# Stores of moved tiles, statistics and normalization put in other steps; transposes of P ahead of the next scores

**Profile.** The page is one execution under the profiler, slowest core; times in us unless marked ns, Lnnn a source line. Parts: engine busy times, 40 slices in busy tenths (PEclk is TensorE's granted clock), DMA queues, the critical chain, the costliest instruction groups (busy, mean ns, idle before and its releaser), DMA issues.

```text
span 4075.7 us, 65288 instructions
## 1 busy us (share of the span) xinstructions
PE 3943.4 (97%) x23168; PEld 3416.3 (84%) x23168; DVE 3053.7 (75%) x3920; ACT 2892.8 (71%) x4881; POOL 2912.8 (71%) x1867
## 2 busy tenths in 40 slices
PE   7999999999999999999999999999999999999997
PEld 5878888888888888888888888888888888888885
DVE  6877777777777777777777777777777777777774
ACT  5677777777777777777777777777777777777763
POOL 3677777777776776777777767777767777677763
PEclk9999999999999999999999999999999999999998
DMA  7778787787877777777787877878778787777785
GB/s 227 238 204 242 214 247 236 223 245 220 247 223 240 234 227 234 228 238 227 232 238 222 243 224 234 243 213 249 228 224 237 223 242 235 229 236 233 222 235 169
DMA packets 798868, 937.80 MB, mean 230 GB/s; under 512 B 62928, under 2 KB 596688, under 8 KB 798544
## 3 DMA queue, kind: packets, MB, share of 16 engines
q1 hardware_dynamic: 798544, 933.63, 76.7%
HBM read 521.81 MB, written 310.90 MB: 204 GB/s over the span
## 4 chain that ended last, share of the span: by engine, by line
PE 80%; DVE 7%; DMA 6%; SPq 3%; issue 1%; POOL 1%; ACT 1%; POOLq 0%; ACTq 0%
PE ps_f L638 28%; PE ps_o L730 21%; PE ps_s L709 20%; PE ps_t L693 9%; DMA x_t<-x 4%; DVE nmax L968 3%; SPq L466 2%; DVE prob L980 2%; DMA p_scr<-prob 1%; DVE pt_lo L974 1%; PE ps_o L683 1%; DVE bn L1025 1%; DMA pt_lo<-p_scr 1%; SPq L440 1%; SPq L441 1%
## 5 line engine op out<-in xcount | busy, mean ns | idle before, releaser
L968 DVE TENSOR_REDUCE nmax<-ps_s 128x1 f32<-128x1024 f32 x1024 | 1241.2, 1213 | 773.9 <-PE ps_s L709 771.2
L1225 POOL TENSOR_TENSOR pt_lo<-pt_lo,pt_hi 128x1024 fp32r<-128x1024 f32 x512 | 1233.0, 2408 | 543.3 <-ACT pt_hi L846 516.0
L833 ACT ACTIVATE prob<-ps_s,nmax 128x1024 f32<-128x1024 f32 x1024 | 1147.8, 1121 | 304.8 <-DVE nmax L968 272.6
L709 PE MATMUL ps_s<-K,Q 128*128 128x512 f32 x4096 | 1150.3, 403 | 36.0 <-DMA p_scr<-prob 30.6
L730 PE MATMUL ps_o<-pt_hi,V 128*128 128x256 f32 x4096 | 1044.1, 293 | 23.1 <-DVE U L997 9.7
L638 PE MATMUL ps_f<-h_hi,w_ring 128*128 128x512 f32 x3024 | 1014.0, 396 | 0.0
L730 PE MATMUL ps_o<-pt_lo,V 128*128 128x256 f32 x4096 | 1009.5, 284 | 0.0
L841 ACT CAST pt_hi<-ps_t 128x512 fp32r<-128x512 f32 x1024 | 552.3, 590 | 629.2 <-PE ps_t L693 627.3
L709 PEld LDWEIGHTS ps_s<-K,Q 128*128 128x128 f32 x4096 | 736.0, 190 | 174.4 <-issue 34.2
L730 PEld LDWEIGHTS ps_o<-pt_hi,V 128*128 128x128 f32 x4096 | 779.7, 190 | 86.5 <-DVE V L985 45.6
L730 PEld LDWEIGHTS ps_o<-pt_lo,V 128*128 128x128 f32 x4096 | 785.0, 192 | 2.7
(11 more groups left out here) (101 smaller groups left out, 3391.3 us busy)
## 6 DMA issues: line engine op xcount, KB each, us to landing
p_scr<-prob SPq DMA_DIRECT2D x2048, 128.0 KB, 2.9
pt_lo<-p_scr SPq DMA_DIRECT2D x512, 512.0 KB, 4.2
w_ring<-w_scr SPq DMA_DIRECT2D x251, 512.0 KB, 4.5
K<-K SPq DMA_DIRECT2D x256, 256.0 KB, 5.4
x_t<-x SPq DMA_DIRECT2D x64, 512.0 KB, 6.2
Q<-kq SPq DMA_DIRECT2D x256, 128.0 KB, 3.1
R<-r_scr SPq DMA_DIRECT2D x128, 256.0 KB, 4.1
res<-x SPq DMA_DIRECT2D x120, 256.0 KB, 3.7
```

The lines of the kernel that those rows point to most:

```text
L709: last = nc.tensor.matmul(ps_s[:, i % 2, half * HALF:(half + 1) * HALF], Q[:, par, hd, t * P128:(t + 1) * P128], keys, start=(hl == 0), st ...
L833: nc.scalar.activation(prob[:, home(i), :], ps_s[:, i % 2, :], ACT.Exp, bias=nmax[:, i % 2:i % 2 + 1], accum_out=rsum[:, par, i:i + 1]).th ...
L968: nc.vector.tensor_reduce(nmax[:, i % 2:i % 2 + 1], ps_s[:, i % 2, :], AX, ALU.max, negate=True).then_inc(max_done, 1)
L1225: nc.gpsimd.tensor_tensor(moved_half(pt_lo, half), moved_half(pt_lo, half).bitcast(fp32), moved_half(pt_hi, half).bitcast(fp32), ALU.subtr ...
```

**Old kernel.**

| | before |
|---|---|
| time, median of 3 (lowest to highest) | 4074.11 us (4072.78 to 4075.68) |
| profiled execution: time, span | 4077.44 us, 4075.7 us |
| busy: TensorE, its weight loads | 3943.4 us (97%), 3416.3 us (84%) |
| busy: VectorE, ScalarE, GpSimd | 3053.7 (75%), 2892.8 (71%), 2912.8 us (71%) |
| mean granted clock of TensorE; of 30 to 138 us; of 4020 us to the end | 0.987; 0.95; 0.78 |
| chain of waits: TensorE, VectorE, DMA | 80%, 7%, 6% of the span |
| VectorE idle for loads of `x_t` ahead of the statistics (L1025) | 99.5 us |
| normalization on VectorE (L1060), mean of one: `x_t`, `U`, `R` | 1033, 1354, 2260 ns |
| TensorE's waits from 138 to 4000 us, all releasers | 73.7 us |

**Computes.**

```python
h = group_norm(x, norm_w, norm_b)              # 32 groups of 16 channels x 1024 positions
qkv = einsum('nchw,oc->nohw', h, qkv_w) + qkv_b
q, k, v = split(qkv, 3)                        # each (16, 8, 64, 1024)
attn = softmax(einsum('nhds,nhdt->nhst', q, k) * 64 ** -0.5, axis=-1)
out = einsum('nhst,nhdt->nhds', attn, v)
out = einsum('nchw,oc->nohw', out, proj_w) + proj_b
return out + x
```

**Patch.** Five things differ. (1) SyncE issues the stores of both moved tiles of a group of four in the step with `i % 4 == 2`; the second was issued one step later. (2) The statistics of the next image's four tiles are taken in steps 3, 7, 11, 15 in place of 7, 9, 11, 13, and their loads issued in steps 0, 3, 6, 9 in place of 6, 8, 10, 12. (3) The last of the four tiles of x, in `R`, is normalized by ScalarE in step 42; it was by VectorE in step 41. (4) VectorE's normalization of the other three goes over the tile in its plain order, and not over every other element first. (5) In steps with `i % 4` of 0 or 1, TensorE transposes P of this step ahead of the scores of two steps on.

```diff
--- before.py
+++ after.py
@@ -56,9 +56,11 @@
 VT_SLOTS = [b + 7 + 2 * j for b in PAIR_START[1:] for j in range(PIECES)]
 PROJ_SLOTS = [25, 27, 41, 43, 57, 59, 61, 63]
 PROJ_SLOTS_LAST = [25, 27, 41, 43, 45, 47, 49, 51]
-STAT_SLOTS = [7, 9, 11, 13]
+STAT_SLOTS = [3, 7, 11, 15]
+STAT_LOADS = [0, 3, 6, 9]
 GN_MEAN_SLOT, GN_VAR_SLOT = 18, 28
-NORM_SLOTS = [31, 33, 35, 41]
+NORM_SLOTS = [31, 33, 35]
+LAST_NORM_SLOT = 42
 H_HI_AT = {40: (0,), 41: (1, 2), 43: (3,)}
 H_LO_AT = {41: (0, 1), 43: (2, 3)}
 X_SLOTS = {17: 2, 39: 3}
@@ -278,6 +280,7 @@
         gn_read = sem("gn_read")
         gn_done = sem("gn_done")
         h32_done = sem("h32_done")
+        last_h32_done = sem("last_h32_done")
         res_done = sem("res_done")
         w_lo_done = sem("w_lo_done")
         bias_done = sem("bias_done")
@@ -539,8 +542,9 @@
                 for q in range(PAIRS * TILES):
                     p, i = q // TILES, q % TILES
                     P = n * PAIRS + p
-                    if by_moves(i):
+                    if i % 4 == 2:
                         write_turned(P, i)
+                        write_turned(P, i + 1)
                     if not has_prev and (k := found(PREP_SLOTS, q)) is not None:
                         load_raw(WSTAGE + k)
                     if not has_prev and (k := found(PREP_SLOTS, q - 2)) is not None:
@@ -564,7 +568,7 @@
                     if (c := proj_at(q - 2, has_prev, has_next)) is not None:
                         store_res(n - 1, c)
                     if has_next:
-                        if (k := found(STAT_SLOTS, q + 1)) is not None:
+                        if (k := found(STAT_LOADS, q)) is not None:
                             load_stat(n + 1, k)
                         if q in X_SLOTS:
                             if X_SLOTS[q] == 3:
@@ -766,12 +770,12 @@
                     if i % 4 == 1 and (i > 1 or p > 0 or has_prev):
                         for odd in range(2):
                             pe.wait_ge(p_out[odd], turned_out(P, i - 4))
+                    if not by_moves(i):
+                        transpose_p(P, i)
                     if i + 2 < TILES:
                         scores(P, p % 2, i + 2)
                     elif p < PAIRS - 1 or has_next:
                         scores(P + 1, (p + 1) % 2, i + 2 - TILES)
-                    if not by_moves(i):
-                        transpose_p(P, i)
                     if i % 2 == 0:
                         back, g = product_at(i)
                         if back == 0 or p > 0 or has_prev:
@@ -876,8 +880,19 @@
                 act.wait_ge(mul_done, P + 1)
                 nc.scalar.copy(a_hi[:, p, :], U[:, p, :]).then_inc(a_hi_done, 1)
 
+            def last_h32_tile(m):
+
+                k = KT - 1
+                act.wait_ge(x_in[k], 16 * x_loads(m, k))
+                act.wait_ge(coef_step, COEF_STEPS * (m + 1))
+                nc.scalar.activation(x_home(k), x_home(k), ACT.Identity, bias=gn_c[:, k:k + 1], scale=gn_a[:, k:k + 1]
+                                     ).then_inc(last_h32_done, 1)
+
             def h_hi_tile(m, k):
-                act.wait_ge(h32_done, m * KT + k + 1)
+                if k == KT - 1:
+                    act.wait_ge(last_h32_done, m + 1)
+                else:
+                    act.wait_ge(h32_done, m * (KT - 1) + k + 1)
                 if k == 0 and not (isinstance(m, int) and m == 0):
                     act.wait_ge(qkv_done, m * PAIRS * CHUNKS)
                 nc.scalar.copy(h_hi[:, k, :], x_home(k)).then_inc(h_hi_done, 1)
@@ -895,6 +910,8 @@
             for b in range(3):
                 w_hi(b)
             for k in range(KT):
+                if k == KT - 1:
+                    last_h32_tile(0)
                 h_hi_tile(0, k)
             for b in range(3, WSTAGE):
                 w_hi(b)
@@ -940,6 +957,8 @@
                             moved_hi(P - 1, 3, half)
                     if (j := a_hi_at(q, has_prev, has_next)) is not None:
                         a_hi_pair(n * PAIRS + j, j % PAIRS)
+                    if has_next and q == LAST_NORM_SLOT:
+                        last_h32_tile(n + 1)
                     for k in H_HI_AT.get(q, ()) if has_next else ():
                         h_hi_tile(n + 1, k)
                     if not has_prev and (k := found(PREP_SLOTS, q - 1)) is not None:
@@ -1056,8 +1075,7 @@
                 if k == 0:
                     dve.wait_ge(coef_step, COEF_STEPS * (m + 1))
                 dve.wait_ge(x_in[k], 16 * x_loads(m, k))
-                every_other = x_home(k).rearrange("p (s e) -> p e s", e=2)
-                nc.vector.tensor_scalar(every_other, every_other, gn_a[:, k:k + 1], gn_c[:, k:k + 1],
+                nc.vector.tensor_scalar(x_home(k), x_home(k), gn_a[:, k:k + 1], gn_c[:, k:k + 1],
                                         ALU.mult, ALU.add).then_inc(h32_done, 1)
 
             def proj_out(m, c):
@@ -1093,7 +1111,8 @@
             for b in range(3):
                 w_lo(b)
             for k in range(KT):
-                h32_tile(0, k)
+                if k < KT - 1:
+                    h32_tile(0, k)
                 if k > 0:
                     h_lo_tile(0, k - 1)
             h_lo_tile(0, KT - 1)
```

**Estimate beforehand.** The prediction took TensorE, busy for 97% of the span, to bound the kernel. From 4074 us it took about 81 us of gain (53.5 + 36 - 8) and added 27 us for the order: 4020 us, range 3975 to 4070.

**Effect.** Run time went up by 5.0%.

The changed kernel took 4273.44 us (median of 4 runs, 4272.17 to 4273.91) against 4073.45 us; the ratio is 1.0496 (95% interval 1.0477 to 1.0515). It is slower by about 200 us.

The account below looks back on a forecast made before the run.

Parts of the forecast that it names:

- The step that failed: On TensorE's order: VectorE's next maximum delays the low part of P by 0.87 us, costing about 27 us.
- The cost that was priced: TensorE's next transposes wait for P's low part in their PSUM bank: 0.2 to 0.3 us, 8 per image, about 27 us.
- The gain of the other parts: TensorE's waits for stores and residual addition, 53.5 us, plus clock, 36, less delayed maximum, 8: about 81 us.
- TensorE's wait for the stores of moved tiles: Spread loads and an earlier store should take nearly all of its 27.2 us between 138 and 4000 us.
- The wait for the residual addition: TensorE's 26.3 us until the projection's PSUM bank is free; R's 2.39 us normalization ahead of the addition goes to ScalarE.
- the 8 us that the delayed maximum was to give back there: At the residual addition, the delayed maximum gives back some 0.5 us per image, 8 us of the gain.
- The clock: TensorE's mean granted clock of 0.987 loses 53 us; the ends hold 17, about 36 us go with the waits.
- the slow case: The new transpose wait is 0.4 us in all 16 places per image, 100 us, lowering the clock: 4095 us; slower: 0.11.

**Why the prediction was wrong.**

The forecast was 4020 us, faster; measured were 4273 us, slower by 4.96%. The main cause is the order of transposes and scores on TensorE in the steps with `i % 4 == 1`. With this order in those steps alone, beside the rest of the change, the kernel took 4221 us; with scores first everywhere it took 4014 us: 207 us.

**The step that failed** was the one on what the order costs. The prediction followed the scores' delay of 0.87 us only to the low part of P and from there to the next transposes, and priced it at 27 us. But VectorE takes its work in program order, and behind that maximum stand, in steps with `i % 4 == 1`, the turn of a moved tile, the low part of P, the addition of the last product and V's low part or the copy of the reciprocals. The next product of P and V overwrites `ps_o` and waits for the last of these. In the one step of the kernel before that was read in time, that chain ended at 2005.09 us, and the product began at 2005.14 us: 0.05 us of slack. In the changed kernel, where V's low part or the copy of the reciprocals comes last (188 places), the product waits 0.8 us on average, nearly all of the 0.87 us; where another reader does (63 places), 0.4 to 0.5 us. That is 178 us between 138 and 4200 us. Over the whole span these waits are 190 us with the new order in those steps alone and 22 us with scores first everywhere: 168 of the 207 us. The transposes' wait for the low part of P adds 19 us (22.4 against 3.0), and a mean granted clock of 0.993 in place of 0.996 about 13 us; the rest was not told apart.

The wait list of TensorE's multiplications in the kernel before hardly shows this chain, with 8.3 us for V. Its weight loads do: they already stood for V's low part in 123 places, 45.6 us, under multiplications that still ran.

VectorE's side bears the cause out: with its turn (1.15 us in the chain) moved behind the additions, TensorE's waits for V and U ahead of its products fell from 134 to 19 us and the time from 4273 to 4146 us. Other waits grew, above all the transposes', to 41 us for their bank and 26 us for ScalarE's exponential.

The Trainium skill, in "PSUM — Partial Sum Buffer" (Engine vs sequencer instructions), says that VectorE's queue is strictly first in, first out. The trace agrees: ScalarE's copy that the addition of a product needs was done at 2050.80 us, and the addition began at 2054.23 us, behind a maximum that had itself waited 1.69 us for its scores.

**The cost that was priced**, the transposes' wait for the low part of the tile before, was of the right kind and too small. In the changed kernel that low part ended at 2049.08 us, when the eight transposes had begun at 2048.62 us; they took 1.17 us in place of 1.04 us and began about 0.1 us late. Where the new order held in both steps and not in those with `i % 4 == 1` alone, the kernel took 4273 in place of 4221 us: 52 us, or 46 us by the ratios. Together with the 19 us above, the wait cost at most some 70 us. The term was 27 us, and 0.2 to 0.3 us in 128 places are 26 to 38 us, so it was taken near the low end of its own range. Little of the cost is in the wait list (25.7 against 22.4 us); the transposes themselves are longer, 561.0 against 534.0 us in all. With transposes first only in steps with `i % 4 == 0` the time was 4016 us, 2 us from scores first: there the delayed maximum is followed by the low part of P alone, and TensorE's transposes hardly waited for it (4.3 us in all).

**The gain of the other parts** had the right causes and was forecast too large. Without the new order they took 4014 against 4065 us, ratio 0.9877, about 50 us; the forecast had 81 us. TensorE's wait for the stores of moved tiles was 27.2 us between 138 and 4000 us, and is gone. VectorE's wait for x tiles fell from 99.5 to 4.3 us. The wait for the residual addition fell from 26.3 to 11.5 us without the new order. With it the wait is gone, so the 8 us that the delayed maximum was to give back there did not come. The clock gave back about 20 us where 36 were forecast: the kernel before had a mean granted clock of 0.987 in the execution that the forecast was read from, but 0.989 to 0.992 (median 0.991) in the seven executions beside the run without the new order, so it lost about (1 - 0.991) x 4065 = 37 us there; in that run the clock was 0.996, and the loss (1 - 0.996) x 4011 = 16 us. What the sum lacked was a new wait: the next scores waited 14.3 us for ScalarE's exponential (4.3 us before). That ScalarE's added normalization, 1.24 us per image, causes it was not tried. As an estimate, 27 + 15 + 21 - 10 = 53 us, close to the 51 us measured.

**The price of the slow case** rested on the same error. It was put at 4095 us with the wait for the transposes' bank. That wait cost at most some 70 us, and the mechanism that cost most of the loss wasn't among the rivals.

**What to carry to other kernels.**

Before an instruction of the bounding engine is delayed, follow what it feeds through every in-order queue to the next instruction of the bounding engine that waits for that queue, also where the data don't connect the two. A list of the waits of TensorE's multiplications shows the waits that exist. The slack that a change eats is read from a timeline, as the time between the end of the last release and the start of what it releases; and weight loads that stand for an engine while the multiplication behind them does not (45.6 us here, against 8.3) tell that this engine only just keeps up. Where a chain on another engine has no slack, the scores that start it go first, and work without a hurry (here the transposes) goes behind.

**What the runs showed of the hardware.**

Many short waits of TensorE went with a full clock, fewer and longer ones with a lower one. Between 316 and 3970 us the product of the changed kernel waited 148 us in 224 pieces of at most 0.9 us. In the same stretch the kernel before waited 57.5 us in all, in 42 pieces of up to 4.0 us. Here is that stretch, first of the changed kernel and then of the kernel before (length, busy of TensorE, its weight loads, VectorE, ScalarE, GpSimd, granted clock, DMA share, GB/s):

```profile
316.00:3970.00 3654.00, 3480.58 (x20306) 2962.43 (x20304) 2630.84 (x3393) 2602.74 (x4277) 2574.11 (x1640) 1.00 0.76 222
```

```profile
316.00:3970.00 3654.00, 3594.93 (x21266) 3122.17 (x21266) 2774.97 (x3556) 2641.91 (x4463) 2682.02 (x1713) 0.99 0.78 232
```

The length of a wait alone doesn't decide it: the changed kernel had transposes waiting up to 2.1 us in this stretch at 1.00. Over the whole span the changed kernel had 0.992 to 0.994, and the kernel before 0.987 in the profiled execution and 0.989 to 0.993 beside the experiments. With the new order alone, where the transposes waited 72.6 us in pieces of up to 4.5 us, it was 0.985 to 0.988. A short stretch of the changed kernel with one wait for the product:

```profile
2043.00:2059.00 16.00, 15.36 (x92) 13.17 (x92) 11.16 (x16) 14.03 (x21) 15.33 (x10) 1.00 0.94 269
```

The Trainium skill, "Perfetto Trace Analysis" (Matmul Optimizations), says that power of the matmul engine follows its utilization and that matmuls are to run back to back. By these traces, a gap of 0.64 us in 16 us left the full 2.4 GHz, and in the kernel before waits of 1.5 and 1.9 us stood ahead of stretches with a mean granted clock of 0.73 and 0.64 of it.

VectorE's normalization in plain order isn't clearly faster than over every other element: `x_t` took 1033 ns on average before and 1117 ns after (1017 ns with scores first), `U` 1354 ns before and 1014 ns after (1339 ns with scores first). The normalization of `R`, 2.26 us on average and 2.39 us at most on VectorE before, is 1.24 us as ScalarE's activation.
